# Attention on one Trainium2 core: the folds of four groups in two parts, and maxima 19 quads ahead

## The chip, the cores and the metric

One core of a Trainium2 chip runs the whole program as one launch. The metric is device time in microseconds, the median of several executions.

## The reference

```python
xn = layernorm(x)                                   # x: 4096 x 512
x + attention(xn, w_qkv, b_qkv) + ffn(xn, w_gate_up, w_proj)

# attention: 16 heads of 32, rotary embedding, causal
scores = einsum('bhqd,bhkd->bhqk', q, k) / sqrt(32)
attn = softmax(where(causal, scores, min))
out = einsum('bhqk,bhkd->bhqd', attn, v)
```

## The kernel before

Three stages follow each other: the projections with the layer norm, the feed-forward part, and attention, which is the one that the diff touches. A head's 4096 queries are eight groups of 512, taken in the order 7, 6, 1, 0, 5, 2, 4, 3; group g meets g + 1 blocks of 512 keys, each pair of group and block being a "quad", 36 a head and 576 in all, the last of a group the diagonal one. In iteration n TensorE makes the four score tiles of quad n + 1 and four tiles for the row maxima of a quad LEAD further on (VectorE reduces them, ahead of use; the first LEAD quads have theirs in a prologue), and then the values of quad n; ScalarE takes the exponentials, GpSimd adds most of them up for the denominators. Three iterations behind a diagonal quad or later, the "fold" of its group collects numerators and denominators in one PSUM bank by small matmuls; an iteration later ScalarE unloads that bank and two matmuls "turn" the result. The group maxima are transposed through the same bank, in iterations that hold no fold and no turn.

Of the kernel before, what the change touches and what calls it, by code (L numbers as in the profile page):

```python
# [30 lines left out]
P = 128  # L31
# [3 lines left out]
HD = D // HEADS  # L35
# [3 lines left out]
TPG = G // P  # L39
# [921 lines left out]
def attend(nc, K, S, out):  # L961

    ORDER = (7, 6, 1, 0, 5, 2, 4, 3)
    SUMMED = (4, 5, 6, 7)
    QUADS = NG * (NG + 1) // 2
    RUN = HEADS * QUADS
    MAXES = TPG * QUADS
    LEAD = 16
    ROW_LEADS = (5, 4, 3)
    AHEAD = LEAD * TPG  # L970
    RING = 10
    GROUPS = 4
    BANKS = 3
    FOLD_LAG = 3
    ROWS = 3 * HD
    MROWS = 2
    LOADS = 12 * DMA
# [4 lines left out]
    quads = [(h, k, g, q) for h in range(HEADS) for k, g in enumerate(ORDER) for q in range(g + 1)]  # L982
# [5 lines left out]
    def diagonal(n):  # L988

        return quads[n][3] == quads[n][2]  # L990
# [7 lines left out]
    adds_by = [0]  # L998
# [13 lines left out]
    def coming(n):  # L1012

        return [p for p in range(AHEAD + TPG * n, AHEAD + TPG * (n + 1)) if p < len(chunks)]
# [5 lines left out]
                ended[n] = ends[p]  # L1020
    ahead_groups = sum(at < AHEAD for at in ends)

    fold_after, turn_in = {}, {}
    for n in range(RUN - 1):
        if diagonal(n):
            at = max([n + FOLD_LAG] + [f + 2 for f in fold_after])
            if at + 2 < RUN:
                fold_after[at], turn_in[at + 1] = n, n
    tail = [n for n in range(RUN) if diagonal(n) and n not in fold_after.values()]

    def together(n):
# [3 lines left out]
    def group(n):  # L1035

        return NG * quads[n][0] + quads[n][1]

    def free(n):

        return n not in fold_after and n not in turn_in and n - 1 not in turn_in

    rows_at, limit = {}, RUN
    for n in sorted(ended, reverse=True):
        kk = ended[n]
        at = next(at for lead in ROW_LEADS for at in range(min(limit - 1, begins[kk] - lead), n + 2, -1) if free(at))
# [3 lines left out]
    with K["scope"], ctx:  # L1050
# [11 lines left out]
        acc = [sb(f"acc{b}", [P, 2, G], F32) for b in range(GROUPS)]  # L1062
# [11 lines left out]
        num, den = misc[:, 0:P], misc[:, P:2 * P]  # L1074
# [12 lines left out]
        sum_done = sem("sum_done")  # L1087
        o_copied = sem("o_copied")
        fold_done = sem("fold_done")
# [9 lines left out]
        def width(n, j):  # L1099

            return slice(j * P if diagonal(n) else 0, G)

        @block.sync
        def _(sp):
# [15 lines left out]
            def spread(kk):  # L1120

                b, h, g = kk % GROUPS, kk // NG, ORDER[kk % NG]
                sp.wait_ge(line_ready, kk + 1)
                sp.dma_start(qst[h % 2][ROWS:ROWS + MROWS, g * G:(g + 1) * G].bitcast(F32),
                             lines[b][:, :].bitcast(F32)).then_inc(row_loaded[b], DMA)
# [35 lines left out]
        def _(pe):  # L1161

            def max_chunk(p):

                h, _, g, t, kc = chunks[p]
                b = h % 2
                q = slice(g * G + t * P, g * G + (t + 1) * P)
                w = (t + 1) * P if kc == g else G
                if p % MAXES == 0:
                    pe.wait_ge(qk_loaded[b], LOADS * (1 + h // 2))  # L1170
                if p >= BANKS:
                    pe.wait_ge(mx_read, p - BANKS + 1)
                pe.matmul(mx[p % BANKS][:, 0:w], qst[b][0:ROWS, q], kst[b][0:ROWS, kc * G:kc * G + w],  # L1173
                          start=True, stop=True).then_inc(mx_ready, 1)

            def turn_maxima(kk):

                pe.wait_ge(nm_ready, kk + 1)
                pe.transpose(misc[0:MROWS * TPG, 0:P], nm[kk % GROUPS][:, :, :].rearrange("p r t -> p (r t)").bitcast(F32),  # L1179
                             K["ident"][:, :]).then_inc(nmt_ready, 1)  # L1180

            def scores(n, j):
# [6 lines left out]
                if m >= BANKS:  # L1189
                    pe.wait_ge(p_ready, m - BANKS + 1)  # L1190
                kb, w, bank = TPG * q + j, width(n, j), st[m % BANKS]
                last = pe.matmul(bank[:, w], kst[b][0:ROWS + MROWS, kb * P:(kb + 1) * P],  # L1192
                                 qst[b][0:ROWS + MROWS, g * G + w.start:(g + 1) * G], start=True, stop=q < g)
                if q == g:
# [17 lines left out]
            def fold_group(n):  # L1212

                h, _, g, _ = quads[n]
                kk, p = group(n), pt[n % RING]
                pe.wait_ge(p_ready, TPG * (n + 1))
                if g > 0:
                    pe.wait_ge(o_copied, copied_by[kk + 1])
                    for t in range(TPG):
                        pe.matmul(num[t * HD:(t + 1) * HD, :], K["fold"][:, :], ot[kk % GROUPS][:, t * P:(t + 1) * P],  # L1220
                                  start=True, stop=False, skip_group_check=True)
                for s in range(TPG + 1):
                    for c in range(TPG):
                        tile = slice(c * HD, (c + 1) * HD)
                        if s <= c:
                            j, t = s, c
                            last = pe.matmul(num[tile, :], vh[h % 2][:, TPG * g + j, :], p[:, j, t * P:(t + 1) * P],  # L1227
                                             start=(g == 0 and j == 0), stop=(j == t), skip_group_check=True)
                        else:
                            j, t = s - c - 1, TPG - 1 - c  # L1230
                            last = pe.matmul(den[tile, :], K["ones_hd"][:, :], p[:, j, t * P:(t + 1) * P],  # L1231
                                             start=(j == 0), stop=(g == 0 and j == t), skip_group_check=True)
                if g in SUMMED:
                    for j in range(TPG):
                        for c in range(TPG):
                            t = TPG - 1 - c
                            pe.matmul(den[c * HD:(c + 1) * HD, :], K["ones_hd"][:, :],  # L1237
                                      pt[(n - 1) % RING][:, j, t * P:(t + 1) * P], start=False, stop=False,
                                      skip_group_check=True)
                if g > 0:  # L1240
                    pe.wait_ge(sum_done, adds_by[n])
                    for c in range(TPG):
                        t = TPG - 1 - c
                        last = pe.matmul(den[c * HD:(c + 1) * HD, :], K["ones_hd"][:, :],  # L1244
                                         acc[kk % GROUPS][:, 0, t * P:(t + 1) * P], start=False, stop=True,
                                         skip_group_check=True)
                last.then_inc(fold_done, 1)

            def turn_group(n):

                pe.wait_ge(folded_ready, group(n) + 1)
                pe.transpose(products, folds[:, 0:P], K["ident"][:, :])  # L1252
                pe.matmul(totals, folds[:, P:2 * P], K["pick"][:, :], start=True, stop=True).then_inc(turn_done, 1)  # L1253

            waiting = []
            for p in range(AHEAD):
                max_chunk(p)
                if p in ends:
                    waiting.append((p + BANKS + 1, ends[p]))
                if waiting and (p == waiting[0][0] or p == AHEAD - 1):  # L1260
                    kk = waiting.pop(0)[1]
                    if kk >= 1:
                        pe.wait_ge(line_ready, kk)
                    turn_maxima(kk)
# [5 lines left out]
            for n in range(RUN):  # L1270
                ahead = coming(n)
                for j in range(TPG):
                    if n + 1 < RUN:
                        scores(n + 1, j)
                    if j < len(ahead):
                        max_chunk(ahead[j])
                if n in rows_at:
                    pe.wait_ge(line_ready, rows_free)
                    if folds_free > 0:
                        pe.wait_ge(fold_read, folds_free)  # L1280
                    turn_maxima(rows_at[n])
                    rows_free = rows_at[n] + 1
                if n in turn_in:
                    turn_group(turn_in[n])
                for m in together(n):
                    values(m)
                if n in fold_after:
                    pe.wait_ge(line_ready, rows_free)
                    if folds_free > 0:
                        pe.wait_ge(fold_read, folds_free)  # L1290
                    fold_group(fold_after[n])
                    folds_free = group(fold_after[n]) + 1
            for n in tail:
                pe.wait_ge(fold_read, folds_free)
                fold_group(n)
                turn_group(n)
                folds_free = group(n) + 1

# [128 lines left out]
        def _(pool):  # L1427
# [5 lines left out]
            for b in range(2):  # L1433
                pool.memset(kst[b][ROWS:ROWS + MROWS, :].bitcast(F32), 1.0).then_inc(ones_set, 1)
            pool.wait_ge(ones_set, 2)
# [88 lines left out]
```

## Time and profile before

| what | value |
|---|---|
| time, median of 3 | 3116.77 us (3116.28 to 3116.85) |
| the profiled execution | 3116.35 us, its span 3114.6 us |
| TensorE matmul busy | 3018.3 us (97%) |
| VectorE busy | 1990.9 us (64%) |
| ScalarE busy | 1684.0 us (54%) |
| GpSimd busy | 1923.2 us (62%) |
| chain that ended last | PE 60%; ACT 2%; DVE 1%; POOL 1% |

PE is TensorE's matmul, PEld its weight load, DVE VectorE, ACT ScalarE, POOL GpSimd. Busy time is the union of an engine's instructions; matmuls overlap in the pipeline, so a busy PE need not be at its peak. Attention runs from 1102.6 us of the span to its end.

### The profile page before, as it was taken

Reading aid. Unit: us, or ns where it says so; the run is one execution under the profiler, and the core shown is the slowest. Engines: PE = TensorE matmul, PEld = TensorE weight load, DVE = VectorE, ACT = ScalarE, POOL = GpSimd, SP = SyncE. Lnnn points to the kernel's source line nnn. Section 1 sums busy time; section 2 is a strip of 40 time slices with the busy share of each in tenths; the row PEclk is TensorE's granted clock in tenths of the full one; section 3 lists DMA queues with packets and bytes.
Section 4 is the critical chain, followed back from the end, with each engine's and each line's share of the span. In section 5 each row is a group of like instructions: output and inputs, shape, how many; then the busy total and the mean of one; then the engine's idle time right before and its main releaser. Section 6 shows DMA issues by size and latency. Waiting matters only on the chain.

```text
span 3114.6 us, 60714 instructions
## 1 busy us (share of the span) xinstructions
PE 3018.3 (97%) x22651; PEld 2060.0 (66%) x22672; DVE 1990.9 (64%) x4370; ACT 1684.0 (54%) x3501; POOL 1923.2 (62%) x1179
## 2 busy tenths in 40 slices
PE   7999699999999989999999999999999999999998
PEld 5676588888888846666666666666666666666654
DVE  7999733333333377767777777777777777777771
ACT  5666433333333326656666666666666566666665
POOL 0000022222222238989889889889898898898897
PEclk9999899999999969999999999999999999999999
DMA  6787551111111322213223123132132231331300
GB/s 246 271 297 285 215 203 51 27 54 54 54 54 42 49 41 39 49 22 52 40 36 48 33 38 54 28 44 47 25 49 42 36 48 29 41 53 25 46 11 15
DMA packets 255775, 225.34 MB, mean 72 GB/s; under 512 B 210171, under 2 KB 211195, under 8 KB 246300
## 3 DMA queue, kind: packets, MB, share of 16 engines
q1 hardware_dynamic: 255516, 221.90, 29.3%
q8 instruction: 161, 2.64, 0.4%
q14 instruction: 98, 0.80, 0.1%
HBM read 133.24 MB, written 88.08 MB: 71 GB/s over the span
## 4 chain that ended last, share of the span: by engine, by line
PE 60%; ACT 2%; DVE 1%; POOL 1%; issue 1%; POOLq 0%
PE st L1192 19%; PE mx L1173 16%; PE pv L1208 14%; PE misc L1231 3%; PE misc L1237 2%; ACT p L1322 1%; PE misc L1227 1%; PE st L1195 1%; PE misc L1220 1%; POOL acc L1439 1%; DVE pmax L1367 1%; PE misc L1244 1%; PE misc L1252 1%; PE misc L1253 0%; PE misc L1179 0%
## 5 line engine op out<-in xcount | busy, mean ns | idle before, releaser
L1322 ACT ACTIVATE p<-st 128x512 f32<-128x512 f32 (+3 forms) x2304 | 1143.6, 577 | 736.3 <-PE st L1192 562.0
L1367 DVE TENSOR_REDUCE pmax<-mx 128x1 f32<-128x512 f32 x1792 | 1155.6, 683 | 512.7 <-PE mx L1173 505.2
L1439 POOL TENSOR_TENSOR acc<-acc,p 128x1024 f32<-128x1024 f32 x544 | 1294.9, 2380 | 55.8 <-POOL acc L1439 25.1
L1192 PE MATMUL st<-cols 98*128 98x512 f32 (+3 forms) x2304 | 930.9, 411 | 7.2 <-ACT p L1322 6.5
L1173 PE MATMUL mx<-cols 96*128 96x512 f32 (+3 forms) x2304 | 921.0, 404 | 7.3 <-PEq L755 6.8
L1192 PEld LDWEIGHTS st<-cols 98*128 98x128 f32 x2304 | 436.2, 190 | 434.3 <-ACT p L1322 270.4
L1173 PEld LDWEIGHTS mx<-cols 96*128 96x128 f32 x2304 | 443.5, 193 | 113.5 <-DVE pmax L1367 42.4
L1208 PE MATMUL pv<-p,vh 128*32 128x512 f32 x3584 | 479.2, 607 | 0.0
L862 PE MATMUL gu<-m_x_hi,cols 128*128 128x512 f32 x1024 | 399.4, 390 | 20.1 <-DMA cols<-w_ternary 20.1
L863 PE MATMUL gu<-m_x_lo,cols 128*128 128x512 f32 x1024 | 399.1, 390 | 0.0
L917 POOL COPY sqa<-sq 128x512 f32<-128x512 f32 x8 | 4.9, 612 | 629.4 <-ACT sq L903 629.4
L920 POOL TENSOR_TENSOR sqa<-sqa,sq 128x512 f32<-128x512 f32 x120 | 156.9, 1308 | 271.2 <-ACT sq L903 271.2
L1439 POOL TENSOR_TENSOR acc<-p 128x1024 f32<-128x1024 f32 x112 | 266.8, 2382 | 38.0 <-ACT p L1322 36.8
L1371 DVE CUSTOM_DVE_ANT_0 masked<-mx,mask_q 128x128 f32<-128x128 f32 (+3 forms) x512 | 246.6, 483 | 40.7 <-PE mx L1173 36.5
L937 DVE TENSOR_TENSOR hf<-sg,gu 128x512 f32<-128x512 f32 x128 | 88.0, 687 | 276.8 <-PE gu L863 235.3
L862 PEld LDWEIGHTS gu<-m_x_hi,cols 128*128 128x128 f32 x1024 | 192.8, 188 | 60.5 <-DMA m_x_lo<-xn_split 20.5
L863 PEld LDWEIGHTS gu<-m_x_lo,cols 128*128 128x128 f32 x1024 | 192.8, 188 | 40.0
L898 ACT ACTIVATE sg<-gu 128x512 f32<-128x512 f32 x128 | 76.6, 598 | 236.2 <-PE gu L863 236.1
L875 PE MATMUL pr<-pr_wt,h_hi 128*128 128x512 f32 x512 | 200.1, 391 | 0.0
L876 PE MATMUL pr<-pr_wt,h_lo 128*128 128x512 f32 x512 | 199.4, 389 | 0.0
L1439 POOL TENSOR_TENSOR acc<-acc 128x512 f32<-128x512 f32 x112 | 143.7, 1283 | 8.8
L1208 PEld LDWEIGHTS pv<-p,vh 128*32 128x32 f32 x3584 | 70.6, 108 | 107.1 <-ACT p L1322 66.4
(126 smaller groups left out, 3501.8 us busy)
## 6 DMA issues: line engine op xcount, KB each, us to landing
cols<-qk_split SPq DMA_DIRECT2D x192, 256.0 KB, 4.6
qk_split<-e_hi SPq DMA_DIRECT2D x64, 256.0 KB, 2.7
qk_split<-e_lo SPq DMA_DIRECT2D x64, 256.0 KB, 3.2
wq<-w_mlp SPq DMA_DIRECT2D x8, 1536.0 KB, 8.2
w_ternary<-wqo SPq DMA_DIRECT2D x16, 768.0 KB, 5.7
xg<-x SPq DMA_DIRECT2D x8, 1024.0 KB, 9.2
v_tokens<-vt SPq DMA_DIRECT2D x32, 256.0 KB, 6.2
xn_split<-x_hi SPq DMA_DIRECT2D x8, 1024.0 KB, 7.2
```

The source lines that it names most:

```text
L862: pe.matmul(out, w, x_hi[:, k, :], start=(k == 0), stop=False)
L863: last = pe.matmul(out, w, x_lo[:, k, :], start=False, stop=(k == KT - 1))
L875: pe.matmul(pr[t % 2][:, :], h_hi[:, j, tok], w, start=(j == 0), stop=False)
L876: last = pe.matmul(pr[t % 2][:, :], h_lo[:, j, tok], w, start=False, stop=(j == HT - 1))
L920: pool.tensor_tensor(sqa[:, :], sqa[:, :], sq[j % 2][:, :], ALU.add).then_inc(sqa_step, 1)
L1173: pe.matmul(mx[p % BANKS][:, 0:w], qst[b][0:ROWS, q], kst[b][0:ROWS, kc * G:kc * G + w], start=True, stop=True).then_inc(mx_ready, 1)
L1192: last = pe.matmul(bank[:, w], kst[b][0:ROWS + MROWS, kb * P:(kb + 1) * P], qst[b][0:ROWS + MROWS, g * G + w.start:(g + 1) * G], start=Tru ...
L1208: last = pe.matmul(pv[j * HD:(j + 1) * HD, :], vh[h % 2][:, TPG * q + j, :], pt[n % RING][:, j, :], start=(q == 0), stop=(q == g - 1), ski ...
L1322: act.activation(pt[n % RING][:, j, w], st[(TPG * n + j) % BANKS][:, w], ACT.Exp, scale=SCALE).then_inc(p_ready, 1)
L1367: dve.reduce_max(pmax[k % 2][:, t, kc:kc + 1], mx[p % BANKS][:, :], axis=AX.X).then_inc(mx_read, 1)
L1371: dve.tensor_tensor_reduce(masked[t][:, 0:w], mx[p % BANKS][:, 0:w], mask_q[:, G - w:G], 1.0, MASKED, ALU.add, ALU.max, pmax[k % 2][:, t, ...
L1439: own.step(pool.tensor_tensor(out, a, b, ALU.add))
```

## The change

For the groups 4, 5, 6 and 7 the fold keeps the numerators and the diagonal quad's denominators in its iteration; the denominator matmuls over the quad before the diagonal and over GpSimd's sum go into a function of their own, `fold_sums`, which runs an iteration later; the turn follows that one. For groups 1, 2 and 3 both parts run in the same iteration, and group 0 has only the first. The schedule keeps the parts and the turns of two groups apart. LEAD goes from 16 to 19, so that 76 tiles of maxima in place of 64 run in the prologue, with those of four whole groups in place of two.

```diff
-    LEAD = 16
+    LEAD = 19
...
+    SPLIT = SUMMED
...
-    fold_after, turn_in = {}, {}
+    fold_after, sums_after, turn_in = {}, {}, {}
     for n in range(RUN - 1):
         if diagonal(n):
-            at = max([n + FOLD_LAG] + [f + 2 for f in fold_after])
-            if at + 2 < RUN:
-                fold_after[at], turn_in[at + 1] = n, n
+            at = max([n + FOLD_LAG] + [t + 1 for t in turn_in])
+            then = at + (quads[n][2] in SPLIT)
+            if then + 2 < RUN:
+                fold_after[at], sums_after[then], turn_in[then + 1] = n, n, n
...
-        return n not in fold_after and n not in turn_in and n - 1 not in turn_in
+        return not (n in fold_after or n in sums_after or n in turn_in or n - 1 in turn_in)
...
+                if g == 0:
+                    last.then_inc(fold_done, 1)
+
+            def fold_sums(n):
+
+                _, _, g, _ = quads[n]
+                kk = group(n)
+                if g == 0:
+                    return
                 if g in SUMMED:
                     for j in range(TPG):
                         for c in range(TPG):
...
-                if g > 0:
-                    pe.wait_ge(sum_done, adds_by[n])
-                    for c in range(TPG):
...
+                pe.wait_ge(sum_done, adds_by[n])
+                for c in range(TPG):
...
                 last.then_inc(fold_done, 1)
...
-                if waiting and (p == waiting[0][0] or p == AHEAD - 1):
+                while waiting and (p == waiting[0][0] or p == AHEAD - 1):
...
                     fold_group(fold_after[n])
                     folds_free = group(fold_after[n]) + 1
+                if n in sums_after:
+                    fold_sums(sums_after[n])
             for n in tail:
                 pe.wait_ge(fold_read, folds_free)
                 fold_group(n)
+                fold_sums(n)
                 turn_group(n)
```

## Rows read from the trace of the kernel before

**Rows 1.** Windows of attention's middle and near its end; columns: window, length, busy times.

```profile
1300.00:3100.00 1800.00, 1787.32 (x16655) 1112.80 (x16658) 1253.03 (x2980) 1117.77 (x2451) 1603.49 (x936) 1.00 0.24 38
...
3050.00:3060.00 10.00, 9.09 (x130) 5.56 (x130) 1.48 (x6) 5.08 (x11) 9.30 (x7) 1.00 0.01 2
```

**Rows 2.** Timeline of ScalarE: start, length, instruction, idle before it and its releaser.

```profile
2013.98 1.09 ACT L1322 ACTIVATE p<-st 128x512 f32<-128x512 f32 x2 [2.54 <-PE st L1192]
...
2017.31 2.06 ACT L1322 ACTIVATE p<-st 128x512 f32<-128x512 f32 x4 [0.98 <-PE st L1192]
2020.25 2.07 ACT L1322 ACTIVATE p<-st 128x512 f32<-128x512 f32 x4 [0.88 <-PE st L1192]
...
2040.43 1.09 ACT L1322 ACTIVATE p<-st 128x512 f32<-128x512 f32 x2 [3.35 <-PE st L1192]
...
2043.76 2.07 ACT L1322 ACTIVATE p<-st 128x512 f32<-128x512 f32 x4 [0.99 <-PE st L1192]
```

**Rows 3.** Timeline of TensorE in the prologue of attention.

```profile
1102.63 21.11 PE L1173 MATMUL mx<-cols 96*128 96x512 f32 x36 [6.82 <-PEq L755]
```

More of the change, by code:

```diff
@@ L1239, in fold_group @@
                                       skip_group_check=True)
-                if g > 0:
-                    pe.wait_ge(sum_done, adds_by[n])
-                    for c in range(TPG):
[L1243 to L1246, printed above, removed]
+                pe.wait_ge(sum_done, adds_by[n])
+                for c in range(TPG):
+                    t = TPG - 1 - c
+                    last = pe.matmul(den[c * HD:(c + 1) * HD, :], K["ones_hd"][:, :],
+                                     acc[kk % GROUPS][:, 0, t * P:(t + 1) * P], start=False, stop=True,
+                                     skip_group_check=True)
                 last.then_inc(fold_done, 1)
```

## The prediction

> In the attention stage TensorE sets the pace: it is busy 1787.32 of 1800 us, with the granted clock at 1.00, while ScalarE is busy 1117.77 and GpSimd 1603.49 [rows 1]. The change removes no matmul. It takes the 20 small matmuls that sum a large group's denominator out of one iteration and puts them behind the values of the next, so on a saturated TensorE the split itself has little to win; it can only win what a fold now leaves behind it.
>
> The rows show little of that. After a large fold ScalarE had idled 3.35 us, after a small one 2.54 us; yet the iteration that follows, which also holds the turn, takes 2043.76 - 2040.43 = 3.33 us behind the large fold and 2017.31 - 2013.98 = 3.33 us behind the small one [rows 2]. A longer burst leaves no backlog that the next iteration pays for. I put the split at 0, with 3 us either way for the new seams, about 64 of them at 0.05 us.
>
> The lead of 19 moves 12 maxima chunks into the prologue, where nothing else runs: 36 chunks took 21.11 us there [rows 3], 0.59 each, so it adds about 7 us. They come back at the end, in three iterations that no longer have maxima. Such an iteration cannot be shorter than ScalarE's four exponentials, 2.06 us of the 2.94 that a plain one takes [rows 2], so at most 2.6 us returns; and GpSimd is already busy 9.30 of 10 us where the maxima have run out [rows 1], so I take 2 us back. Sum: 3116.8 + 7 - 2 + 0, about 3121 us.
>
> The strongest way to the other side: the bursts hide stalls inside busy matmul records, and spreading them saves 0.25 us in each of 64 large groups, 16 us, which less the 5 us ends at 3106 us.
>
> I predict 3121 us, 8 times in 10 between 3110 and 3126 us. Faster by over 0.2%: 0.18; within 0.2%: 0.49; slower by over 0.2%: 0.33.

## The result and the profile after

The changed kernel takes 3303.59 us (median; 3302.07 to 3304.46) against 3116.81 us before: ratio 1.0599, 95% interval 1.0581 to 1.0617, so 187 us slower. Its profiled execution has a span of 3302.0 us and a mean granted TensorE clock of 0.957, where before it was 0.984.

The window of attention's middle, as in [rows 1] (window, length, busy times of PE, PEld, DVE, ACT and POOL, granted clock, DMA share, GB/s), and the TensorE timeline of the prologue, as in [rows 3], after the change, with the first scores before it as the last line:

```profile
1300.00:3100.00 1800.00, 1667.16 (x15054) 1043.64 (x15053) 1173.23 (x2776) 1028.98 (x2232) 1461.03 (x859) 0.95 0.24 38
```

```profile
1103.29 21.11 PE L1175 MATMUL mx<-cols 96*128 96x512 f32 x36 [6.81 <-PEq L755]
...
1147.48 1.62 PE L1194 MATMUL st<-cols 98*128 98x512 f32 x3
```

```profile
1140.18 1.62 PE L1192 MATMUL st<-cols 98*128 98x512 f32 x3
```

TensorE, which had idled 13 us in that window, now idles 133 us. The prologue is about as it was priced: the first scores start at 1147.48 us where they had started at 1140.18, 7.3 us later. Of these 0.7 us come from ahead of attention (it begins at 1103.29 instead of 1102.63), so the prologue itself grew by 6.6 us, and that is all it explains.

ScalarE's timeline around a large group's fold in two parts and its turn, as in [rows 2] (here group 5; the large fold there is group 7's):

```profile
2059.24 2.06 ACT L1335 ACTIVATE p<-st 128x512 f32<-128x512 f32 x4 [0.84 <-PE st L1194]
2063.40 1.09 ACT L1335 ACTIVATE p<-st 128x512 f32<-128x512 f32 x2 [2.10 <-PE st L1194]
...
2066.73 2.06 ACT L1335 ACTIVATE p<-st 128x512 f32<-128x512 f32 x4 [0.98 <-PE st L1194]
```

The longest burst that ScalarE sits through, now that of the second part, has shrunk, from 3.35 us idle to 2.10, and the iteration that follows it, with the turn, takes 2066.73 - 2063.40 = 3.33 us, as it did before. The split saves nothing there. The time is lost elsewhere. These are TensorE's own waits in the same window (who waited for whom: us in all, times, longest):

```profile
PE mx L1175 <- DMA cols<-qk_split: 69.7, 14, 5.5
PE misc L1181 <- POOL nm L1462: 55.5, 14, 4.2
PE misc L1222 <- issue: 2.6, 13, 0.2
```

Neither of the first two was there before. Each comes once a head: 4.0 us for GpSimd, and right behind it 5.0 us for the load. TensorE's timeline of one such place:

```profile
2010.57 0.45 PE L1175 MATMUL mx<-cols 96*128 96x512 f32 x1
2015.06 0.27 PE L1181 MATMUL misc<-ident,nm 128*8 128x128 f32 x1 [4.04 <-POOL nm L1462]
2015.19 0.76 PE L1194 MATMUL st<-cols 98*128 98x512 f32 x1
2021.01 0.80 PE L1175 MATMUL mx<-cols 96*128 96x512 f32 x1 [5.06 <-DMA cols<-qk_split]
...
2026.27 0.50 PE L1194 MATMUL st<-cols 98*128 98x512 f32 x1
```

L1181 transposes the maxima of group 4 in iteration 16, and it waits for GpSimd's negated copy. GpSimd's timeline shows why that is late:

```profile
2002.98 4.86 POOL L1452 TENSOR_TENSOR acc<-acc,p 128x1024 f32<-128x1024 f32 x2 [0.18 <-POOL acc L1452]
2008.02 4.80 POOL L1452 TENSOR_TENSOR acc<-acc,p 128x1024 f32<-128x1024 f32 x2 [0.18 <-POOL acc L1452]
2012.90 1.26 POOL L1452 TENSOR_TENSOR acc<-acc 128x512 f32<-128x512 f32 x1
2014.45 0.19 POOL L1461 CAST nm<-gmax 128x4 fp32r<-128x4 f32 x1 [0.29 <-POOL acc L1452]
2014.72 0.20 POOL L1462 TENSOR_TENSOR nm<-gmax,nm 128x4 fp32r<-128x4 f32 x1
```

In the long groups 7 and 6 GpSimd needs 5.0 us for a quad (2002.98 to 2008.02), TensorE about 3 (2.94 for a plain iteration in [rows 2]). So when TensorE is at iteration 16, GpSimd still adds quad 12, and the negation stands behind those adds in its program. It waited for no maxima: its idle time ended with its own adds.

The second wait is for a load that stands in the DMA queue behind the line which the first wait delays. The queue's timeline, in the changed kernel and then in the kernel before, each with iteration 16's line of maxima (`cols<-lines`) and the last of the twelve loads of the next head's q and k rows (`cols<-qk_split`):

```profile
2015.66 0.62 SPq L1126 DMA_DIRECT2D cols<-lines  x1
2016.33 0.39 SPq L745 DMA_DIRECT2D cols<-qk_split  x1
```

```profile
2057.39 0.62 SPq L1124 DMA_DIRECT2D cols<-lines  x1
2058.05 0.39 SPq L745 DMA_DIRECT2D cols<-qk_split  x1
```

In both kernels the last load is issued in iteration 16, behind the line. Before, the next head's first maxima, which need it, come in iteration 36 - 16 = 20; now they come in 36 - 19 = 17. The load is issued at 2016.33 and the maxima start at 2021.01.

Finally the windows of 5 us across the two waits show the granted clock (third figure from the end):

```profile
2010.00:2015.00 5.00, 1.02 (x7) 0.66 (x5) 2.09 (x5) 1.26 (x4) 4.47 (x6) 1.00 0.09 16
2015.00:2020.00 5.00, 0.89 (x2) 0.37 (x2) 0.00 (x0) 0.86 (x2) 3.47 (x2) 0.52 0.61 75
2020.00:2025.00 5.00, 3.99 (x23) 2.81 (x27) 2.75 (x5) 1.79 (x3) 0.74 (x3) 0.50 0.06 4
2025.00:2030.00 5.00, 5.00 (x92) 3.70 (x88) 2.19 (x6) 2.07 (x4) 4.03 (x2) 0.96 0.10 17
```

TensorE comes out of the waits at half clock and works there for some 4 us.

### The profile page after: what moved, and what is told of

Read it like the earlier page. It is cut to its first block, busy times and chain, and to the rows that moved or that the text cites. A ratio compares the mean times of both kernels' runs of the same rounds, so it can differ in the third digit from the quotient of the medians.

```text
span 3302.0 us, 60735 instructions
## 1 busy us (share of the span) xinstructions
PE 3071.2 (93%) x22672; PEld 2093.1 (63%) x22672; DVE 1995.9 (60%) x4370; ACT 1697.6 (51%) x3501; POOL 1921.1 (58%) x1179
## 4 chain that ended last, share of the span: by engine, by line
PE 44%; POOL 16%; DVE 2%; DMA 2%; issue 2%; ACT 1%; POOLq 0%; SPq 0%; DVEq 0%
POOL acc L1452 15%; PE st L1194 13%; PE mx L1175 11%; PE pv L1210 10%; PE misc L1233 3%; DMA cols<-qk_split 2%; DVE pmax L1380 1%; PE misc L1248 1%; PE misc L1229 1%; PE misc L1222 1%; ACT p L1335 1%; PE st L1197 1%; PE misc L1254 1%; PE misc L1262 1%; PE misc L1181 0%
## 5 line engine op out<-in xcount | busy, mean ns | idle before, releaser
L1175 PE MATMUL mx<-cols 96*128 96x512 f32 (+3 forms) x2304 | 934.1, 411 | 84.2 <-DMA cols<-qk_split 74.6
L1194 PE MATMUL st<-cols 98*128 98x512 f32 (+3 forms) x2304 | 948.9, 418 | 5.2 <-ACT p L1335 4.5
L1194 PEld LDWEIGHTS st<-cols 98*128 98x128 f32 x2304 | 445.2, 194 | 405.8 <-ACT p L1335 238.3
L1175 PEld LDWEIGHTS mx<-cols 96*128 96x128 f32 x2304 | 453.2, 197 | 192.6 <-DMA cols<-qk_split 82.1
L1461 POOL CAST nm<-gmax 128x4 fp32r<-128x4 f32 x128 | 23.8, 186 | 213.2 <-DVE gmax L1394 190.3
```

## The experiments

Theory A: the lead of 19 moves two points of the schedule, the transposition of group 4 into iteration 16 and the next head's first maxima into iteration 17, and each meets something that is not ready. Rival B: the seams of the split folds cost the time.

### The lead alone

The kernel before, nothing split. The `while` belongs to the longer prologue, which may transpose more than one group at its last tile.

```diff
-    LEAD = 16
+    LEAD = 19
...
-                if waiting and (p == waiting[0][0] or p == AHEAD - 1):
+                while waiting and (p == waiting[0][0] or p == AHEAD - 1):
```

> The kernel before with LEAD 19 and nothing split. Theory A (once a head, the lead of 19 puts the transposition of group 4's maxima into iteration 16 and the next head's first maxima into iteration 17, so TensorE waits 4 us for GpSimd's negation and then 5 us for the last q/k load): the schedule has both here too, so 3290 to 3310 us, TensorE idle about 9 us a head, in two waits. Rival B (the seams of the split folds cost the time): about 3122 us, that is the time before plus 7 us of prologue less 2. Where A holds and seams cost something as well, the time lies between.

Measured: 3306.3 us (one run), before 3116.9 us. TensorE's waits, from 1300 to 3100 us:

```profile
PE mx L1173 <- DMA cols<-qk_split: 63.1, 13, 5.1
PE misc L1179 <- POOL nm L1449: 54.8, 14, 4.2
```

The whole loss is there without any split, with the same two waits. Rival B falls as the cause of the loss.

### The loads three iterations earlier

The changed kernel, with the q and k loads moved as far as the maxima were:

```diff
-    LOAD_AT = 5
+    LOAD_AT = 2
```

> The changed kernel with LOAD_AT 2 in place of 5: the twelve q/k loads of the next head are issued in iterations 2 to 13, three earlier. Theory A: the wait of the maxima for the q/k load (5.1 us a head in the trace) goes, the wait of the transposition for GpSimd (4.0 us) stays; with some of the half-clock stretch behind the wait gone too, 3303.6 - 15 x (5.1 to 7) = 3199 to 3227 us. Rival B: no change, 3303 us.

Measured: 3228.75 us (one run), 74.8 us less than the changed kernel, 2 us above A's range. TensorE's longest wait in the same window, and one such place:

```profile
PE misc L1181 <- POOL nm L1462: 56.4, 14, 4.2
```

```profile
1979.10 0.45 PE L1175 MATMUL mx<-cols 96*128 96x512 f32 x1
1983.68 0.37 PE L1181 MATMUL misc<-ident,nm 128*8 128x128 f32 x1 [4.13 <-POOL nm L1462]
...
1990.14 0.50 PE L1194 MATMUL st<-cols 98*128 98x512 f32 x1
```

The wait for the load is gone, the one for GpSimd is as it was.

### The negation one quad earlier

The changed kernel, with GpSimd's negation of group 4's maxima ahead of the adds of quad 12:

```diff
-                if n - 1 in ended:
+                if n - 1 in ended and ORDER[ended[n - 1] % NG] != 4:
                     negate(ended[n - 1])
+                if n in ended and ORDER[ended[n] % NG] == 4:
+                    negate(ended[n])
```

> The changed kernel with GpSimd's negation of group 4's maxima one quad earlier in its program (ahead of the adds of quad 12, not 13); the loads stay. Theory A: the 4.0 us wait of the transposition for GpSimd goes, the wait for the load stays at 3 to 5 us since the last load is still issued behind iteration 16's line: 3303.6 - 15 x 4.0 = 3244 us, within 3225 to 3260. A variant A2 (the load is late only because the transposition is): both waits go, about 3130 us. Rival B: 3303 us.

Measured: 3228.95 us (one run), within A's range. TensorE's longest wait, and one such place in its timeline:

```profile
PE mx L1175 <- DMA cols<-qk_split: 73.3, 14, 5.6
```

```profile
1985.12 0.45 PE L1175 MATMUL mx<-cols 96*128 96x512 f32 x1
1985.41 0.27 PE L1181 MATMUL misc<-ident,nm 128*8 128x128 f32 x1
1985.44 0.47 PE L1194 MATMUL st<-cols 98*128 98x512 f32 x1
1991.28 0.79 PE L1175 MATMUL mx<-cols 96*128 96x512 f32 x1 [5.37 <-DMA cols<-qk_split]
...
1996.32 0.51 PE L1194 MATMUL st<-cols 98*128 98x512 f32 x1
```

The DMA queue at that place, with the loads of iterations 15 and 16 and iteration 16's line:

```profile
1983.32 0.39 SPq L745 DMA_DIRECT2D cols<-qk_split  x1
1986.01 0.62 SPq L1126 DMA_DIRECT2D cols<-lines  x1
1986.67 0.39 SPq L745 DMA_DIRECT2D cols<-qk_split  x1
```

The transposition no longer waits, the maxima still wait for the load: A2, by which the load is late only because the transposition is, falls. The load goes out at 1986.67, behind the line, when TensorE has already waited since 1985.91, and its data come 4.6 us later. What part of this wait is due to the place behind the line, and what part to the date, no run shows, since loads three iterations earlier change both. An estimate from these rows: issued right behind the load of iteration 15, at about 1983.7, it would have come at about 1988.3, so that some 2.4 of the 5.4 us would have stayed.

### Both

The changed kernel with the two edits together: the loads three iterations earlier and the negation one quad earlier.

> The changed kernel with the loads three iterations earlier and the negation of group 4 one quad earlier. Theory A: no wait of TensorE over 1 us is left in the middle of a head, the granted clock is 1.00 there, and the time is that of the kernel before plus the longer prologue (7.3 us in the trace) less up to 2.6 us at the end: 3118 to 3126 us. Rival B (seams of the split): what they cost, up to 180 us, stays.

Measured: 3122.3 us (median of 10 runs, 3119.34 to 3123.35), ratio to before 1.0016, interval 1.0006 to 1.0025. The window of attention's middle and one place like those above, here without a wait:

```profile
1300.00:3100.00 1800.00, 1787.23 (x16651) 1113.29 (x16649) 1251.00 (x2977) 1126.41 (x2454) 1604.46 (x936) 1.00 0.24 38
```

```profile
1940.77 0.44 PE L1175 MATMUL mx<-cols 96*128 96x512 f32 x1
1941.05 0.27 PE L1181 MATMUL misc<-ident,nm 128*8 128x128 f32 x1
1941.08 0.48 PE L1194 MATMUL st<-cols 98*128 98x512 f32 x1
1941.40 0.40 PE L1175 MATMUL mx<-cols 96*128 96x512 f32 x1
...
1944.83 0.50 PE L1194 MATMUL st<-cols 98*128 98x512 f32 x1
```

TensorE is busy 1787.23 of 1800 us, where before it was 1787.32 [rows 1]. With the two waits gone, the split and the lead of 19 together cost 5.4 us. The profiled executions show where: TensorE's last matmul comes 6.0 us later than before (3113.09 and 3107.09). Of that 0.9 us lie ahead of attention, the prologue adds 6.6, the loop from the first scores to the end of iteration 16 of the last head takes 1897.4 us where it took 1898.3, and the stretch from there to the end, which holds the three iterations that lost their maxima, 68.0 where it took 68.6. The split without the longer lead was not tried: with the split, the schedule finds no free iteration for every transposition at a lead of 15, 16 or 17.

The stretch from the last maxima of iteration 16 to the first score behind the next fold gives the price of each wait. It takes 1944.83 - 1940.77 = 4.06 us here and 2026.27 - 2010.57 = 15.70 us in the changed kernel, 11.64 more a head. Of that 9.10 us are the two waits. Of the other 2.5 us, 1.8 fall behind the second wait, where the same matmuls ran at half clock: 2026.27 - 2021.01 = 5.26 us against 1944.83 - 1941.40 = 3.43.

## Why the prediction was wrong

The main cause of the 187 us is that the maxima now run 19 quads ahead in place of 16 (the lead), not the split. With only the lead raised, and no fold split, the kernel took 3306.3 us, as much as the changed one with 3303.6. The longer lead moves two points of the schedule once a head, and at each TensorE meets a wait that it did not have. Group 4's maxima are now transposed in iteration 16, where before it was 24, and there TensorE waits 4.0 us for GpSimd's negated copy. The next head's first maxima now come in iteration 17 where before it was 20, and there TensorE waits 5.0 us for the last of the twelve q and k loads, issued in iteration 16. With the loads issued three iterations earlier the time was 3228.8 us, with the negation one quad earlier 3229.0 us, and with both 3122.3 us, 181.3 us less than the changed kernel: so the two waits and what follows them are nearly all of the loss.

Step by step:

- TensorE sets the pace, and the split removes nothing from it: for the split this held. The denominator matmuls moved, and with both waits removed the split kernel's TensorE is busy 1787.23 of 1800 us, against 1787.32 before. That TensorE would go on setting the pace did not hold with the lead of 19: in the changed kernel it idles 133 of 1800 us.
- A longer fold leaves no backlog, so the split is worth 0: this held within what can be seen. ScalarE's longest idle time at a large fold fell from 3.35 to 2.10 us, and the iteration behind it takes 3.33 us before and after. With both waits removed, the loop from the first scores to iteration 16 of the last head took 1897.4 us against 1898.3 before, within the 3 us that the prediction allowed.
- The prologue grows by 7 us: this held, 6.6 us in the trace from the first maxima to the first scores.
- The end of attention gives back 2 us: it gave back less. With both waits removed, the stretch from iteration 16 of the last head to the last matmul took 68.0 us where it took 68.6 before, so 0.6 us.
- "Sum: 3116.8 + 7 - 2 + 0, about 3121 us": this step failed. It took the lead for a quantity of work moved from the loop to the prologue. In the loop a lead is also a date: it says by when the next head's q and k rows have to be loaded and when a group's maxima are known, and from these the kernel's schedule places the transpositions. Neither date was held against what has to be ready by then. That is a missing term of about 12 us a head (181.3 us over the 15 heads that have a next one), and with the two dates mended the time was 3122.3 us, close to the 3121 us of the sum without the term.
- "the bursts hide stalls inside busy matmul records": the way to the other side was not seen; no run came below the kernel before.

What made each wait. The changed schedule leaves iterations 17 to 24 without a place for a transposition, since they hold folds, second parts, turns or the iteration after a turn; with the lead alone the placing rule takes 16 because, counted back from iteration 22 (five ahead of the group's first quad, 27), it is the first free one. Before, the group's last maxima came in iteration 15 and not in 12, too late for a place at 16. In iteration 16 GpSimd is behind: it takes 5.0 us for a quad of a long group where TensorE takes about 3, so it still adds quad 12, and the negation stands in its program behind those adds. Moving the negation ahead of them removed the wait. For the loads, iteration 16 was early enough while the rows were needed in iteration 20, and too late for 17. The last load is also issued behind that iteration's line of maxima, 0.67 us after it in the trace (2015.66 and 2016.33), so a late transposition holds it up as well. With the transposition on time the wait for the load remained, 5.4 us: the load went out at 1986.67, right behind the line (1986.01), 0.8 us after TensorE had begun to wait, and landed 4.6 us later. By an estimate from that trace some 3 us of the 5.4 are due to the place behind the line and 2.4 to the date; no run parted the two.

The Trainium skill, in "DMA: Bandwidth & Descriptors", section "Anatomy of one DMA — SWDGE (gpsimd) path", says that DMA engines do not wait on semaphores and that such a wait is held on the issuing sequencer. The trace agrees, here for SyncE's queue: the load does not appear (2016.33) until the line that stands ahead of it in the queue's program has gone out (2015.66).

The waits cost more than they last. TensorE's granted clock was 1.00 when they began and 0.50 from 2020 to 2025 us, that is 1.2 in place of 2.4 GHz, when it worked again; the stretch around them takes 11.64 us more than without them, of which 9.10 are idle. The Trainium skill, in "TensorE: Matmul & The Clock Gate", section "HAM oscillation", describes a kernel that waits for a DMA in each of its tiles and restarts each tile at the slow clock. The trace agrees, once a head.

## What to carry to other kernels

A change of how far ahead work runs has to be read as a change of dates: for each thing that the earlier work needs, look up when it is issued and when it lands, in iterations, and compare it with the new date of use. Where a program places work by rule (the first free iteration), work out the new places before the sum is made, and look at how far behind the engine that feeds them is just there; an engine that keeps up on average can be late behind its long groups, here GpSimd by four quads. That TensorE idled only 13 of 1800 us before the change told nothing of how near the next wait was.

## What the runs showed of the hardware that was not expected

The two waits do not add up. Against the kernel without either (3122.3 us), GpSimd's wait alone cost 3228.75 - 3122.3 = 106.5 us and the load's alone 3228.95 - 3122.3 = 106.7 us, but both together 181.3 us. The slow clock behind the waits was paid once: with GpSimd's wait alone, 4.13 us, the stretch from the last maxima of iteration 16 to the first score behind the next fold took 11.04 us against 4.06 without waits, so 2.9 us on top of the wait; with the load's wait alone, 5.37 us, it took 1996.32 - 1985.12 = 11.20, so 1.8 on top; and with both waits, 9.10 us, it took 15.70, so 2.5 on top of both, not 4.6. The windows of the kernel that has GpSimd's wait alone show the granted clock there:

```profile
1980.00:1985.00 5.00, 1.32 (x4) 1.11 (x5) 0.62 (x3) 0.66 (x2) 4.55 (x5) 0.82 0.00 0
1985.00:1990.00 5.00, 5.00 (x54) 3.63 (x53) 2.84 (x5) 2.00 (x4) 4.55 (x5) 0.50 0.34 53
```

Behind this one wait TensorE worked for about 5 us at 0.50. The gap between the 213 us of the single costs and the 181 us of both is 2.1 us a head over 15 heads, which is the size of one such loss.
